# The last batch's second half of queries in two blocks of 128, and its first half's square and last sum on GpSimd

## The chip, the cores and the metric

The kernel runs on one core of a Trainium2 chip. The metric is the device time of one execution in microseconds (us), the median of the runs. The engines are TensorE (PE, with its weight loads as PEld), VectorE (DVE), ScalarE (ACT), GpSimd (POOL) and SyncE, whose queue (SP) issues nearly all transfers.

## The reference

One layer with adaptive layer norm, for `x` of 8 batches, 512 tokens and 128 channels, in float32. `mod` is made from a condition vector and gives a shift, a scale and a gate for each of the two halves (`ga` and `gb` are kept at least 0.25 from zero):

```python
h = _layernorm(x) * (1 + ca) + sa
f = h @ W + b                                  # attention: queries, keys, values are all f
e = einsum('bsd,btd->bst', f, f) + clip(|s - t|, 0, 10) * 0.01
x = x + ga * einsum('bst,btd->bsd', softmax(e), f)
h = _layernorm(x) * (1 + cb) + sb
xr, xk = mixes of h with the token before it (mu_r, mu_k)
r = sigmoid(xr @ W_r.T);  k = square(relu(xk @ W_k.T))
x = x + gb * r * (k @ W_v.T)
```

## The kernel before

Every engine has its instruction stream written out by hand, and semaphores join them. A batch has 512 tokens: `NT` = 4 blocks of 128 on the partitions. Step `t` of the main loop does the attention of batch `t`, the first layer norm of later batches, and the channel mix of batches `t-1` and `t-2`, so that five streams overlap. PSUM is eight banks: `E` (`scores0` to `scores3`), `O` (`pv0`, `pv1`), `A` (`bank_a`) and `C` (`bank_c`).

In step `LAST` = 7 no later batch is left to overlap with, so the work goes by halves of the queries (two blocks each). What follows is the order around the change.

- **Attention of batch 7.** PE sums `pT` times `ftok` over four key blocks for two query blocks into `bank_a` (half 0), then for two into `pv1` (half 1); a column of ones gives the softmax's sum. For each half DVE takes the reciprocal `rl` (L675), adds the scaled result to `xs` (L679, one instruction a block), takes statistics (L487) and merges them (L493) into `mv`. POOL makes `rstd` from them (L250, L252). DVE then normalizes half 0 and half 1 into `xn2` (L513), after the statistics of both.
- **On PE after that:** `k` and `r` of batch 6 (L776, L727), the transposes of half 0 (`last_h2T`), `v` of batch 6 (`v_of`), the transposes of half 1, and then for batch 7 by halves: `k` 0, `r` 0, `k` 1, `v` 0, `r` 1, `v` 1.
- **On ACT:** four `u` (L463, the share of the token before), and for each half `krT` (relu, L362), `kaT` (square, L365) and the tanh for `r` (L372).
- **On DVE:** `xkT` and `xrT` by halves (L689, L695). Between `xkT` 1 and `xrT` 1 stands the gated product `gv` of batch 6 (L537). Then for each half of batch 7 `last_gv` (L537) and the sum into `ys` (L706).
- **On POOL:** `wv_g`, the weights of `v` times the batch's gate (L302), and the sum `ys` of batch 6 (L306), which waits for `gv` of batch 6.
- **On SP:** the store of batch 6 (L231, 256 KB) once POOL has its `ys`, then the stores of the two halves of batch 7 (L234, 128 KB each), in that order, each waiting for its sum.

Of the kernel before, what the change touches and what calls it, by code (L numbers as in the profile page):

```python
# [21 lines left out]
def adaln_attention_channelmix_kernel(  # L22
# [26 lines left out]
    with ExitStack() as ctx:  # L49
# [6 lines left out]
        def sem(name):  # L56
            return ctx.enter_context(nc.semaphore(name))
# [140 lines left out]

        F0 = (A, C)

        block = ctx.enter_context(nc.Block())

        @block.sync
        def _(sp):
            def tokens(dram, b, js):
                return dram[b].rearrange("(j p) d -> p j d", p=P)[:, js.start:js.stop]

            for h in range(2):
                sp.dma_start(xs[:, 0, 2 * h:2 * h + 2], tokens(x, 0, blocks(h))).then_inc(x0_in[h], 16)

            sp.dma_start(wm[:, 2 * D:], wmod[:, 2 * D:]).then_inc(wmod_in, 16)
            sp.dma_start(wa[:], attn_w).then_inc(wa_in, 16)
            sp.dma_start(b_col, attn_b.rearrange("(p a) -> p a", a=1)).then_inc(wa_in, 16)
            sp.dma_start(xs[:, 1], tokens(x, 1, range(NT))).then_inc(x1_in, 16)
            for n, dram in enumerate((w_r, w_k, w_v)):
                sp.dma_start(ffn_w[:, n], dram).then_inc(w_in, 16)
            for column, dram in ((mu_r_col, mu_r), (mu_k_col, mu_k)):
                sp.dma_start(column, dram.rearrange("(p a) -> p a", a=1)).then_inc(w_in, 16)
            sp.dma_start(xs[:, 2], tokens(x, 2, range(NT))).then_inc(x2_in, 16)

            sp.wait_ge(dve_gate, 2)
            sp.dma_start(gate_dram, gate[:].rearrange("b g d -> b (g d)")).then_inc(gate_out, 16)
            sp.wait_ge(gate_out, 16)
            sp.dma_start(gates[:, 1:].rearrange("p b g d -> p (b g d)"),
                         gate_dram[1:].rearrange("(a b) n -> a (b n)", a=1).to_broadcast(
                             [P, 2 * (B - 1) * D])).then_inc(gates_in, 16)
            for b in range(3, B):
                sp.dma_start(xs[:, b], tokens(x, b, range(NT))).then_inc(x_rest_in, 16)
            for b in range(LAST):
                sp.wait_ge(pool_y, b + 1)  # L230
                sp.dma_start(tokens(out, b, range(NT)), ys[:, b]).then_inc(stored, 16)  # L231
            for h in range(2):
                sp.wait_ge(dve_y, h + 1)
                sp.dma_start(tokens(out, LAST, blocks(h)), ys[:, LAST, 2 * h:2 * h + 2]).then_inc(stored, 16)  # L234
            sp.wait_ge(stored, 16 * (B + 1))

        @block.gpsimd
        def _(pool):
# [32 lines left out]

            def rstd2_of(b):
                at_least(pool, act_xn2, 2 * b)
                for n in (2 * b, 2 * b + 1):
                    if b < LAST:
                        rstd(blocks(n % 2), n, mv2, ve2, nm2, rstd2, sh2, dve_mv2, pool_ve2, 2 * n, pool_rstd2, pool_sh2)
                    else:
                        rstd_only(blocks(n % 2), n, mv2, ve2, rstd2, dve_mv2, pool_ve2, 2 * LAST + n, pool_rstd2)

            def mix_columns():  # L280

# [29 lines left out]
            for t in STEPS:  # L311
# [4 lines left out]
                if t + 2 < B:  # L316
# [2 lines left out]
                    at_least(pool, act_xn, t + 1)  # L319
                    rstd1_of(t + 2)  # L320
                if t == LAST:
                    gated_wv(LAST - 1)
                if is_mixed(t - 2):
                    add_mix(t - 2)
# [4 lines left out]
                    pool.tensor_tensor(fT_lo[:], fT[:], fT_hi[:].bitcast(F32), ALU.subtract).then_inc(pool_fT_lo, 1)  # L329
                if 0 <= t:  # L330
                    rstd2_of(t)
            gated_wv(LAST)
            add_mix(LAST - 1)

        @block.scalar
        def _(act):
# [126 lines left out]
                    act.activation(u[:, LAST, m, h * H + 1:h * H + H + 1], bank_of[h][:, 0:H], ACT.Identity,  # L463
                                   scale=before[:, m, LAST:], bias=modT[:, LAST, 2:3]).then_inc(act_u, 1)
            for h in range(2):
                squared_relu(LAST + h, half(h), O[h][:, 0:H])
                tanh(LAST + h, half(h), E[h][:, 0:H])

        @block.vector
        def _(dve):  # L470
# [35 lines left out]
                block_stats(b, range(NT), st1, dve_st1)  # L506
                merged_stats(range(NT), st1, mv1, dve_st1, dve_mv1, NT * b)

            def normalize(dst, b, h, mv, rs, s_rstd, n, done):

                dve.wait_ge(s_rstd, n + 1)
                for j in blocks(h):
                    ins = dve.tensor_scalar(dst[:, j], xs[:, b, j], mv[:, j, 0:1], rs[:, j:j + 1],  # L513
                                            ALU.subtract, ALU.mult)
                ins.then_inc(done, 1)
# [29 lines left out]
            dve.tensor_scalar(silu[:], silu2[:], 0.5, None, ALU.mult).then_inc(dve_silu, 1)  # L545
            dve.wait_ge(x0_in[1], 16)
            stats(0, blocks(1), st1, mv1, dve_st1, dve_mv1, 2)
            normalize(xn, 0, 0, mv1, rstd1, pool_rstd1, 0, dve_xn0)

            md = O[1][:].rearrange("p (m r b) -> p b m r", m=4, b=B)[:, :, :, 0]  # L550

# [3 lines left out]
                dve.tensor_scalar(modT[:, :, m + 1:m + 2], md[:, :, m + 1:m + 2], 1.0, None, ALU.add).then_inc(dve_mod, 1)  # L555

            modulation(0)
            normalize(xn, 0, 1, mv1, rstd1, pool_rstd1, 1, dve_xn0)

            dve.wait_ge(act_absd, 1)  # L560
            dve.tensor_scalar(bias[:], absd[:], float(MAX_DISTANCE), SCALE, ALU.min, ALU.mult).then_inc(dve_bias, 1)
# [48 lines left out]
            for t in STEPS:  # L610
# [56 lines left out]
                if 0 <= t:  # L667
                    at_least(dve, dve_x1, NT * t)
                    at_least(dve, pool_ve2, 4 * t)
                    at_least(dve, dve_mv2, 2 * t)  # L670
                    for h in range(2):

                        ob = pv_bank(t, h)[:, 0:2 * (D + 1)].rearrange("p (j d) -> p j d", j=2)
                        dve.wait_ge(pe_pv, 2 * t + h + 1)
                        dve.reciprocal(rl[:, 2 * h:2 * h + 2], ob[:, :, D]).then_inc(dve_rl, 1)  # L675
                        dve.wait_ge(dve_rl, 2 * t + h + 1)
                        for j in range(2):
                            n = 2 * h + j
                            dve.scalar_tensor_tensor(xs[:, t, n], ob[:, j, 0:D], rl[:, n:n + 1], xs[:, t, n],  # L679
                                                     ALU.mult, ALU.add).then_inc(dve_x1, 1)  # L680
                        dve.wait_ge(dve_x1, NT * t + 2 * h + 2)
                        stats(t, blocks(h), st2, mv2, dve_st2, dve_mv2, NT * t + 2 * h)

            normalize(xn2, LAST, 0, mv2, rstd2, pool_rstd2, 2 * LAST, dve_last_xn2)
            normalize(xn2, LAST, 1, mv2, rstd2, pool_rstd2, 2 * LAST + 1, dve_last_xn2)
            def last_mixed_for_k(h):
                dve.wait_ge(act_u, 2 * (LAST + h) + 1)
                dve.wait_ge(pe_k, LAST)
# [9 lines left out]
            last_mixed_for_k(0)  # L698
            last_mixed_for_r(0)
            last_mixed_for_k(1)  # L700
            gated_v(LAST - 1, slice(0, S), v_bank(LAST - 1)[:])
            last_mixed_for_r(1)
            for h in range(2):
                gated_v(LAST + h, half(h), O[h][:, 0:H])
                dve.wait_ge(dve_gv, LAST + h + 1)
                dve.tensor_tensor(ys[:, LAST, 2 * h:2 * h + 2], xs[:, LAST, 2 * h:2 * h + 2],  # L706
                                  last_gv[:, half(h)].rearrange("p (j d) -> p j d", j=2), ALU.add).then_inc(dve_y, 1)

        @block.tensor
        def _(pe):  # L710
# [106 lines left out]
                    pe.matmul(E[i][:, half(h)], ones_r[rows], nmx_row[rows, 2 * h:2 * h + 2].rearrange("p j s -> p (j s)"),  # L817
                              start=False, stop=True, skip_group_check=True).then_inc(pe_shift, 1)

            def pv_of_half(h, ks):  # L820
                if h == 1:
                    pe.wait_ge(dve_gv, LAST - 1)
                for k in ks:
                    pe.wait_ge(act_exp, NT * LAST + NT * h + k + 1)
                    for j in range(2):
                        mm = pe.matmul(pv_bank(LAST, h)[:, j * (D + 1):(j + 1) * (D + 1)], pT[:, k, blk(2 * h + j)],  # L826
                                       ftok[:, k], start=(k == 0 and j == 0), stop=(k == NT - 1),
                                       skip_group_check=True)
                if k == NT - 1:
                    mm.then_inc(pe_pv, 1)  # L830

            def last_step():
# [92 lines left out]


            def last_h2T(h):
                pe.wait_ge(dve_last_xn2, h + 1)
                each_block(blocks(h), lambda j: E[h][:, blk(j % 2)], lambda j: xn2[:, j], ident[:], pe_h2T, True)
                if h == 1:  # L930
                    pe.wait_ge(act_tanh, LAST)
                each_block(blocks(h), lambda j: F0[h][:, blk(j % 2)], lambda j: xn2[:, j], ident[:], pe_h2T_for_r, True)
# [7 lines left out]
                each_block(blocks(h), lambda j: E[h][:, blk(j % 2)], lambda j: xrT[:, blk(j)], wrT, pe_r)  # L940

            def last_v(h):
                pe.wait_ge(act_ka, LAST + h + 1)
                pe.wait_ge(pool_wv, LAST + 1)
                each_block(blocks(h), lambda j: O[h][:, blk(j % 2)], lambda j: kaT[:, blk(j)], wv_g[:], pe_v)

            last_h2T(0)
            v_of(LAST - 1)
# [1 line left out]
            last_k(0)  # L950
            last_r(0)
            last_k(1)
            last_v(0)
            last_r(1)
            last_v(1)


# [24 lines left out]
```

## Time and profile before

| | |
|---|---|
| median of 2 runs | 117.83 us (117.69 to 117.98) |
| the profiled execution | 117.74 us, span 115.9 us, granted TensorE clock 0.995 |
| busy share of the span | PE 93%, PEld 75%, DVE 78%, ACT 73%, POOL 49% |
| chain that ended last, by engine | PE 85%, DVE 5%, DMA 3%, ACT 2%, issue 2%, POOL 1% |
| PV of batch 7's half 1 on PE ends | 105.3 us |
| DVE's last instruction ends | 113.7 us |

The busy shares are means over the whole span. The change lies in its last 13 us, where each engine works on one batch alone, and there the order of time in the rows below says more than the shares. "Chain" is the work followed back from the last instruction, at each step to what released it.

### The profile page before, as it was taken

The numbers are of one execution on the slowest core, as the hardware profiler recorded it, in microseconds if no ns is written. First come the engines' busy times: TensorE is split into PE (matmuls) and PEld (weight loads), VectorE is DVE, ScalarE is ACT, GpSimd is POOL, SyncE is SP. The second block draws the span as 40 slices with busy tenths as digits, with TensorE's granted clock in tenths as the row PEclk, the third lists the DMA queues.
The fourth block names the chain that finished last, engine by engine and source line by source line (L and its number), as shares of the span: only waits on it lengthen the run. The fifth ranks groups of instructions, "written<-read, shape, count | busy, mean of one in ns | idle before, by whom it ended". The sixth has DMA issues, their size and how long they took to land.

```text
span 115.9 us, 2294 instructions
## 1 busy us (share of the span) xinstructions
PE 108.3 (93%) x695; PEld 87.2 (75%) x695; DVE 90.1 (78%) x331; ACT 84.9 (73%) x171; POOL 56.9 (49%) x128
## 2 busy tenths in 40 slices
PE   4969999998999999999999999999999999899980
PEld 4545759884978598878888788869786988787960
DVE  5686983889569978797969966997598577978672
ACT  3355669658988897879797888789778837843870
POOL 5325058731684098507970598139830684143340
PEclk9999999999999999999999999999999999999998
DMA  2960099600000003000300021000300030011006
GB/s 78 260 161 1 3 315 305 156 2 0 3 0 0 0 8 90 0 3 0 90 6 0 0 62 28 0 0 6 90 0 3 0 99 0 0 52 38 0 0 181
DMA packets 9963, 5.91 MB, mean 51 GB/s; under 512 B 848, under 2 KB 9696, under 8 KB 9952
## 3 DMA queue, kind: packets, MB, share of 16 engines
q1 hardware_dynamic: 9792, 5.65, 17.1%
q10 hardware_dynamic: 160, 0.14, 0.4%
q8 instruction: 5, 0.08, 0.3%
q14 instruction: 6, 0.05, 0.1%
HBM read 3.68 MB, written 2.11 MB: 50 GB/s over the span
## 4 chain that ended last, share of the span: by engine, by line
PE 85%; DVE 5%; DMA 3%; ACT 2%; issue 2%; POOL 1%; SPq 0%; DVEq 0%
PE pv L918 22%; PE scores L853 7%; PE scores L858 7%; PE bank_a L790 6%; PE scores L859 6%; PE pv L727 6%; PE bank_c L727 5%; PE bank_a L776 4%; PE bank_a L725 3%; DMA xs<-in_L_attn_x_dram 3%; PE pv L725 3%; PE bank_c L725 2%; PE bank_a L826 2%; PE scores L904 2%; PE pv L826 2%
## 5 line engine op out<-in xcount | busy, mean ns | idle before, releaser
L918 PEld LDWEIGHTS pv<-ftok,pT 128*128 128x128 f32 x224 | 26.0, 191 | 3.8 <-issue 3.7
L918 PE MATMUL pv<-ftok,pT 128*128 128x129 f32 x224 | 26.5, 276 | 0.0
L583 DVE CUSTOM_DVE_ANT_0 scores<-scores,bias 128x512 f32<-128x512 f32 x32 | 21.3, 715 | 6.6 <-PE scores L859 6.6
L342 ACT ACTIVATE xn<-xs,sh,rstd 128x128 f32<-128x128 f32 x56 | 23.9, 497 | 2.3 <-POOL sh L263 2.2
L261 POOL TENSOR_TENSOR rstd<-ve,neg_half 128x2 f32<-128x2 f32 (+1 forms) x21 | 16.9, 805 | 1.8
L258 POOL TENSOR_SCALAR ve<-mv 128x2 f32<-128x2 f32 (+1 forms) x21 | 4.0, 192 | 26.3 <-DVE mv L493 25.2
L487 DVE BATCH_NORM_STATS2 st<-xs 128x6 f32<-128x128 f32 x64 | 14.8, 282 | 1.4 <-DMA xs<-in_L_attn_x_dram 0.8
L357 ACT ACTIVATE pT<-scores 128x512 f32<-128x512 f32 x28 | 14.5, 602 | 1.8 <-PE scores L904 1.8
L853 PE MATMUL scores<-fT_hi 128*128 128x512 f32 x32 | 13.3, 414 | 0.0
L306 POOL TENSOR_TENSOR ys<-xs,gv 128x512 f32<-128x512 f32 x7 | 9.0, 1279 | 8.2 <-DVE gv L537 8.2
L858 PE MATMUL scores<-fT_hi,fT_lo 128*128 128x512 f32 x32 | 12.6, 393 | 0.0
L859 PE MATMUL scores<-fT_lo,fT_hi 128*128 128x512 f32 x32 | 12.6, 393 | 0.0
L405 ACT ACTIVATE u<-bank_c,modT,before 128x512 f32<-128x512 f32 x14 | 10.3, 777 | 2.1 <-PE bank_c L725 1.7
L727 PEld LDWEIGHTS bank_c<-ffn_wT,xrT 128*128 128x128 f32 x56 | 7.4, 192 | 3.3 <-issue 3.3
L329 POOL TENSOR_TENSOR fT_lo<-fT,fT_hi 128x512 fp32r<-128x512 f32 x7 | 8.9, 1270 | 1.4 <-ACT fT_hi L353 1.4
L679 DVE SCALAR_TENSOR_TENSOR xs<-pv,rl,xs 128x128 f32<-128x128 f32 x30 | 9.1, 347 | 0.5
L348 ACT ACTIVATE hT<-pv,modT 128x512 f32<-128x512 f32 x7 | 5.4, 775 | 4.1 <-PE pv L725 4.1
L675 DVE RECIPROCAL rl<-pv 128x2 f32<-128x2 f32 x15 | 2.5, 168 | 7.5 <-PE pv L918 6.5
L790 PE MATMUL bank_a<-hT,wa 128*128 128x512 f32 x14 | 7.8, 640 | 0.4 <-DVE ftok L589 0.2
L727 PE MATMUL pv<-wv_g,kaT 128*128 128x128 f32 x56 | 8.1, 285 | 0.0
L493 DVE BATCH_NORM_AGGREGATE mv<-st 128x2 f32<-128x6 f32 x64 | 7.9, 165 | 0.0
L362 ACT ACTIVATE krT<-bank_a 128x512 f32<-128x512 f32 x6 | 3.6, 599 | 5.7 <-PE bank_a L776 5.7
(132 smaller groups left out, 209.5 us busy)
## 6 DMA issues: line engine op xcount, KB each, us to landing
xs<-in_L_attn_x_dram SPq DMA_DIRECT2D x7, 256.0 KB, 5.8
out_dram<-ys SPq DMA_DIRECT2D x7, 256.0 KB, 2.3
gates<-gate_dram SPq DMA_DIRECT2D x1, 896.0 KB, 4.9
xs<-in_L_attn_x_dram SPq DMA_DIRECT2D x2, 128.0 KB, 2.8
wm<-in_L_wmod_dram SPq DMA_DIRECT2D x1, 256.0 KB, 3.7
out_dram<-ys SPq DMA_DIRECT2D x2, 128.0 KB, 2.1
wm<-in_L_wmod_dram ACTq DMA_DIRECT2D x1, 128.0 KB, 3.2
wa<-in_L_attn_W_dram SPq DMA_DIRECT2D x1, 64.0 KB, 2.8
```

What stands on the lines that cost most here:

```text
L261: pool.tensor_tensor(rs[:, js], ve[:, js], neg_half[:, js], ALU.pow).then_inc(s_rstd, 1)
L342: ins = act.activation(dst[:, j], xs[:, b, j], ACT.Identity, scale=rs[:, j:j + 1], bias=sh[:, j:j + 1])
L357: act.activation(pT[:, i], E[i][:], ACT.Exp).then_inc(act_exp, 1)
L405: act.activation(u[:, b, m, cols.start + 1:cols.stop + 1], src, ACT.Identity, scale=before[:, m, b:b + 1], bias=modT[:, b, 2:3]).then_inc( ...
L487: dve.bn_stats(st[:, j], xs[:, b, j]).then_inc(s_st, 1)
L583: dve.tensor_tensor_reduce(E[i][:], E[i][:], bias[:, (NT - 1 - i) * P:(NT - 1 - i) * P + S], 1.0, LOWEST, ALU.add, ALU.max, mx[:, i:i + 1] ...
L727: mm = pe.matmul(dst(j), lhsT(j), rhs, start=True, stop=True)
L790: pe.matmul(A[:], wa[:], hT[:], start=True, stop=True).then_inc(pe_fT, 1)
L853: pe.matmul(E[i][:], fT_hi[:, blk(i)], fT_hi[:], start=True, stop=False)
L858: pe.matmul(E[i][:], fT_lo[:, blk(i)], fT_hi[:], start=False, stop=False)
L859: pe.matmul(E[i][:], fT_hi[:, blk(i)], fT_lo[:], start=False, stop=True).then_inc(pe_scores, 1)
L918: mm = pe.matmul(O[h][:, j * (D + 1):(j + 1) * (D + 1)], pT[:, k, blk(2 * h + j)], ftok[:, k], start=(k == 0 and j == 0), stop=(k == NT - ...
```

## The change

The second half of batch 7's queries is taken in two blocks. `LAST_PARTS` has blocks 0 and 1, block 2 and block 3, with PV banks `bank_a`, `pv1` and `scores2`; the reciprocal, the sum, the statistics, `rstd` and the normalization follow the three parts. At the end, POOL makes `kaT` of half 0 (a product of `krT` with itself) instead of ACT, and POOL instead of DVE makes the sum `ys` of half 0; a second tile `last_wv_g` for batch 7 is written earlier in the program. PE takes `r` 1 ahead of `v` 0. DVE takes `xrT` 1 ahead of batch 6's `gv`, and its last product stays in PSUM (`pv1`). SP stores half 1 ahead of half 0.

```diff
+        LAST_PARTS = (range(0, 2), range(2, 3), range(3, 4))
+        def last_pv_bank(n):
+            return (A, O[1], E[2])[n]
...
-            for h in range(2):
-                sp.wait_ge(dve_y, h + 1)
+            for h, done in ((1, dve_y), (0, pool_last_y)):
+                sp.wait_ge(done, 1)
                 sp.dma_start(tokens(out, LAST, blocks(h)), ys[:, LAST, 2 * h:2 * h + 2]).then_inc(stored, 16)
...
+                else:
+                    for i, js in enumerate(LAST_PARTS):
+                        rstd_only(js, 2 * LAST + i, mv2, ve2, rstd2, dve_mv2, pool_ve2, 4 * LAST + i, pool_rstd2)
...
                 if t == LAST:
+                    pool.tensor_tensor(last_wv_g[:], wvT, gates[:, LAST, 1], ALU.mult).then_inc(pool_last_wv, 1)
                     gated_wv(LAST - 1)
...
-            gated_wv(LAST)
+            pool.wait_ge(act_relu, LAST + 1)
+            pool.wait_ge(pe_v, LAST)
+            pool.tensor_tensor(kaT[:, half(0)], krT[:, half(0)], krT[:, half(0)], ALU.mult).then_inc(pool_last_ka, 1)
             add_mix(LAST - 1)
+            pool.wait_ge(dve_gv, LAST + 1)
+            pool.tensor_tensor(ys[:, LAST, 0:2], xs[:, LAST, 0:2], last_gv[:, half(0)].rearrange("p (j d) -> p j d", j=2),
+                               ALU.add).then_inc(pool_last_y, 1)
...
-                squared_relu(LAST + h, half(h), O[h][:, 0:H])
+                act.wait_ge(pe_k, LAST + h + 1)
+                act.activation(krT[:, half(h)], O[h][:, 0:H], ACT.Relu).then_inc(act_relu, 1)
+            act.wait_ge(act_relu, LAST + 2)
+            act.wait_ge(pe_v, LAST)
+            act.activation(kaT[:, half(1)], krT[:, half(1)], ACT.Square).then_inc(act_ka, 1)
+            for h in range(2):
                 tanh(LAST + h, half(h), E[h][:, 0:H])
...
+                    for i, js in enumerate(LAST_PARTS if t == LAST else (blocks(0), blocks(1))):
...
+            for i, js in enumerate(LAST_PARTS):
+                normalize(xn2, LAST, js, mv2, rstd2, pool_rstd2, 2 * LAST + i, dve_last_xn2)
...
             last_mixed_for_k(1)
+            last_mixed_for_r(1)
             gated_v(LAST - 1, slice(0, S), v_bank(LAST - 1)[:])
-            last_mixed_for_r(1)
...
+            gated_v(LAST, half(0), O[0][:, 0:H])
+            dve.wait_ge(pe_v, LAST + 2)
+            dve.wait_ge(act_tanh, LAST + 2)
+            dve.scalar_tensor_tensor(O[1][:, 0:H], last_th_r[:, half(1)], 1.0, O[1][:, 0:H], ALU.add,
+                                     ALU.mult).then_inc(dve_gv, 1)
+            dve.wait_ge(dve_gv, LAST + 2)
+            dve.tensor_tensor(ys[:, LAST, 2:4], xs[:, LAST, 2:4], O[1][:, 0:H].rearrange("p (j d) -> p j d", j=2),
+                              ALU.add).then_inc(dve_y, 1)
...
             last_k(1)
+            last_r(1)
             last_v(0)
-            last_r(1)
             last_v(1)
```

DVE, from the PV of half 1 to the first normalization, before:

```order
L675 RECIPROCAL rl<-pv1 128x2 [waits pe_pv]
L679 SCALAR_TENSOR_TENSOR xs<-pv1,rl,xs 128x128 [waits dve_rl]
L679 SCALAR_TENSOR_TENSOR xs<-pv1,rl,xs 128x128
L487 BN_STATS st2<-xs 128x6 [waits dve_x1]
L487 BN_STATS st2<-xs 128x6
L493 BN_AGGR mv2<-st2 128x2 [waits dve_st2] x2
L513 TENSOR_SCALAR xn2<-xs,mv2,rstd2 128x128 [waits pool_rstd2]
```

and now:

```order
L696 RECIPROCAL rl<-pv1 128x1 [waits pe_pv]
L699 SCALAR_TENSOR_TENSOR xs<-pv1,rl,xs 128x128 [waits dve_rl]
L507 BN_STATS st2<-xs 128x6 [waits dve_x1]
L513 BN_AGGR mv2<-st2 128x2 [waits dve_st2]
L696 RECIPROCAL rl<-scores2 128x1 [waits pe_pv]
L699 SCALAR_TENSOR_TENSOR xs<-scores2,rl,xs 128x128 [waits dve_rl]
L507 BN_STATS st2<-xs 128x6 [waits dve_x1]
L513 BN_AGGR mv2<-st2 128x2 [waits dve_st2]
L533 TENSOR_SCALAR xn2<-xs,mv2,rstd2 128x128 [waits pool_rstd2]
```

One group of pairs became two groups of single blocks, and every instruction of a group waits for the one ahead of it; the first normalization still stands behind both.

DVE from `xkT` 1 to its end, before (`gv` is batch 6, `last_gv` batch 7):

```order
L689 SCALAR_TENSOR_TENSOR xkT<-scores1,now,u 128x256 [waits pe_k,act_u]
L537 SCALAR_TENSOR_TENSOR gv<-th_r,scores3 128x512 [waits pool_y,act_tanh,pe_v]
L695 SCALAR_TENSOR_TENSOR xrT<-bank_c,now,u 128x256 [waits pe_r,act_u]
L537 SCALAR_TENSOR_TENSOR last_gv<-last_th_r,pv0 128x256 [waits act_tanh,pe_v]
L706 TENSOR_TENSOR ys<-xs,last_gv 128x256 [waits dve_gv]
```

and now:

```order
L710 SCALAR_TENSOR_TENSOR xkT<-scores1,now,u 128x256 [waits pe_k,act_u]
L716 SCALAR_TENSOR_TENSOR xrT<-bank_c,now,u 128x256 [waits pe_r,act_u]
L557 SCALAR_TENSOR_TENSOR gv<-th_r,scores3 128x512 [waits pool_y,act_tanh,pe_v]
L557 SCALAR_TENSOR_TENSOR last_gv<-last_th_r,pv0 128x256 [waits act_tanh,pe_v]
L729 SCALAR_TENSOR_TENSOR pv1<-last_th_r,pv1 128x256 [waits act_tanh,pe_v]
```

Batch 6's `gv` moved behind `xrT` 1, which waits for the last `u` of ACT.

POOL's last instructions now, where before the sum of batch 6 (`ys<-xs,gv`) stood behind the last `wv_g` and was the last:

```order
L260 TENSOR_TENSOR rstd2<-ve2,neg_half 128x1 [waits pool_ve2]
L344 TENSOR_TENSOR kaT<-krT 128x256 [waits pe_v,act_relu]
L315 TENSOR_TENSOR ys<-xs,gv 128x512 [waits dve_gv]
L347 TENSOR_TENSOR ys<-xs,last_gv 128x256 [waits dve_gv]
```

The sum of batch 6 stands between the two new instructions on half 0 of batch 7.

## Rows read from the trace of the kernel before

**Rows 1.** Chain of waits, last pieces: start us, us, engine, tile, line.

```profile
108.10 0.89 PE scores L727 x8
...
110.39 0.70 PE pv L936 x2
111.09 0.67 PE pv L727 x4
111.76 0.45 PE scores L727 x4
112.20 0.56 PE pv L727 x4
...
112.79 0.43 DVE last_gv L537
...
113.25 0.42 DVE ys L706
```

**Rows 2.** Windows of the end: busy us by engine, clock, DMA share, GB/s.

```profile
112.20:113.20 1.00, 0.55 (x5) 0.36 (x4) 0.85 (x3) 0.38 (x1) 0.08 (x1) 1.00 0.00 0
113.20:114.20 1.00, 0.00 (x0) 0.00 (x0) 0.43 (x2) 0.00 (x0) 0.00 (x0) 1.00 0.98 274
114.20:115.20 1.00, 0.00 (x0) 0.00 (x0) 0.00 (x0) 0.00 (x0) 0.00 (x0) 0.79 0.90 250
```

**Rows 3.** Timeline of SP: issues of batch 6's store and of the last store.

```profile
112.31 0.37 SPq L231 DMA_DIRECT2D out_dram<-ys  x1
...
113.70 0.37 SPq L234 DMA_DIRECT2D out_dram<-ys  x1
```

**Rows 4.** Timeline of DVE around the second half's statistics: start, us, line, tiles.

```profile
104.76 0.30 DVE L493 BATCH_NORM_AGGREGATE mv<-st 128x2 f32<-128x6 f32 x2
105.34 0.17 DVE L675 RECIPROCAL rl<-pv 128x2 f32<-128x2 f32 x1 [0.28 <-PE pv L826]
105.55 0.61 DVE L679 SCALAR_TENSOR_TENSOR xs<-pv,rl,xs 128x128 f32<-128x128 f32 x2
106.19 0.49 DVE L487 BATCH_NORM_STATS2 st<-xs 128x6 f32<-128x128 f32 x2
106.60 0.30 DVE L493 BATCH_NORM_AGGREGATE mv<-st 128x2 f32<-128x6 f32 x2
106.82 0.57 DVE L513 TENSOR_SCALAR xn<-xs,mv,rstd 128x128 f32<-128x128 f32 x2
107.99 0.60 DVE L513 TENSOR_SCALAR xn<-xs,mv,rstd 128x128 f32<-128x128 f32 x2 [0.60 <-POOL rstd L252]
```

**Rows 5.** Page, part 5: the same DVE operations over the program, mean of one.

```profile
L487 DVE BATCH_NORM_STATS2 st<-xs 128x6 f32<-128x128 f32 x64 | 14.8, 282 | 1.4 <-DMA xs<-in_L_attn_x_dram 0.8
...
L679 DVE SCALAR_TENSOR_TENSOR xs<-pv,rl,xs 128x128 f32<-128x128 f32 x30 | 9.1, 347 | 0.5
...
L493 DVE BATCH_NORM_AGGREGATE mv<-st 128x2 f32<-128x6 f32 x64 | 7.9, 165 | 0.0
```

**Rows 6.** Groups of POOL by form: busy us, mean ns.

```profile
L306 POOL TENSOR_TENSOR ys<-xs,gv 128x512 f32<-128x512 f32 x7 | 9.0, 1279 | 8.2 <-DVE gv L537 8.2
...
L302 POOL TENSOR_TENSOR wv_g<-ffn_wT,gates 128x128 f32<-128x128 f32 x8 | 3.7, 460 | 3.9 <-PE pv L727 2.8 <-PE scores L727 1.1
```

**Rows 7.** Timeline of ACT, DVE and POOL around batch 6's gated product.

```profile
99.98 0.46 POOL L302 TENSOR_TENSOR wv_g<-ffn_wT,gates 128x128 f32<-128x128 f32 x1 [2.79 <-PE pv L727]
...
109.71 0.56 ACT L463 ACTIVATE u<-bank_c,modT,before 128x256 f32<-128x256 f32 x1
109.85 0.48 DVE L689 SCALAR_TENSOR_TENSOR xkT<-scores,now,u 128x256 f32<-128x256 f32 x1 [0.39 <-ACT u L463]
110.16 0.38 ACT L362 ACTIVATE krT<-pv 128x256 f32<-128x256 f32 x1
110.25 0.68 DVE L537 SCALAR_TENSOR_TENSOR gv<-th_r,scores 128x512 f32<-128x512 f32 x1
...
111.01 1.28 POOL L306 TENSOR_TENSOR ys<-xs,gv 128x512 f32<-128x512 f32 x1 [1.48 <-DVE gv L537]
```

More of the change, by code:

```diff
@@ L121, in adaln_attention_channelmix_kernel @@
         wv_g = sb("wv_g", [P, D])
+        last_wv_g = sb("last_wv_g", [P, D])
         th_r = sb("th_r", [P, S])
@@ L158, in adaln_attention_channelmix_kernel @@
         pe_h2T_for_r = sem("pe_h2T_for_r")
+        pool_last_wv, pool_last_ka, pool_last_y = (sem(n) for n in ("pool_last_wv", "pool_last_ka", "pool_last_y"))
         act_xn2, pe_h2T, act_u, dve_xk, dve_xr, pool_one_less, pool_mix = (
@@ L273, in rstd2_of @@
                 at_least(pool, act_xn2, 2 * b)
-                for n in (2 * b, 2 * b + 1):
-                    if b < LAST:
+                if b < LAST:
+                    for n in (2 * b, 2 * b + 1):
                         rstd(blocks(n % 2), n, mv2, ve2, nm2, rstd2, sh2, dve_mv2, pool_ve2, 2 * n, pool_rstd2, pool_sh2)
-                    else:
-                        rstd_only(blocks(n % 2), n, mv2, ve2, rstd2, dve_mv2, pool_ve2, 2 * LAST + n, pool_rstd2)
+                else:
+                    for i, js in enumerate(LAST_PARTS):
+                        rstd_only(js, 2 * LAST + i, mv2, ve2, rstd2, dve_mv2, pool_ve2, 4 * LAST + i, pool_rstd2)
             def mix_columns():
@@ L507, in stats1, with normalize @@
                 merged_stats(range(NT), st1, mv1, dve_st1, dve_mv1, NT * b)
-            def normalize(dst, b, h, mv, rs, s_rstd, n, done):
+            def normalize(dst, b, js, mv, rs, s_rstd, n, done):
                 dve.wait_ge(s_rstd, n + 1)
-                for j in blocks(h):
+                for j in js:
                     ins = dve.tensor_scalar(dst[:, j], xs[:, b, j], mv[:, j, 0:1], rs[:, j:j + 1],
@@ L547, in _ @@
             stats(0, blocks(1), st1, mv1, dve_st1, dve_mv1, 2)
-            normalize(xn, 0, 0, mv1, rstd1, pool_rstd1, 0, dve_xn0)
+            normalize(xn, 0, blocks(0), mv1, rstd1, pool_rstd1, 0, dve_xn0)
             md = O[1][:].rearrange("p (m r b) -> p b m r", m=4, b=B)[:, :, :, 0]
@@ L557, in _ @@
             modulation(0)
-            normalize(xn, 0, 1, mv1, rstd1, pool_rstd1, 1, dve_xn0)
+            normalize(xn, 0, blocks(1), mv1, rstd1, pool_rstd1, 1, dve_xn0)
             dve.wait_ge(act_absd, 1)
@@ L670, in _ @@
                     at_least(dve, dve_mv2, 2 * t)
[L671 to L678, printed above, removed]
+                    for i, js in enumerate(LAST_PARTS if t == LAST else (blocks(0), blocks(1))):
+                        ob = (last_pv_bank(i) if t == LAST else O[i])[:, 0:len(js) * (D + 1)].rearrange(
+                            "p (j d) -> p j d", j=len(js))
+                        dve.wait_ge(pe_pv, 2 * t + i + 1)
+                        dve.reciprocal(rl[:, js.start:js.stop], ob[:, :, D]).then_inc(dve_rl, 1)
+                        dve.wait_ge(dve_rl, 2 * t + i + 1)
+                        for j, n in enumerate(js):
                             dve.scalar_tensor_tensor(xs[:, t, n], ob[:, j, 0:D], rl[:, n:n + 1], xs[:, t, n],
                                                      ALU.mult, ALU.add).then_inc(dve_x1, 1)
[L681 to L685, printed above, removed]
+                        dve.wait_ge(dve_x1, NT * t + js.stop)
+                        stats(t, js, st2, mv2, dve_st2, dve_mv2, NT * t + js.start)
+            for i, js in enumerate(LAST_PARTS):
+                normalize(xn2, LAST, js, mv2, rstd2, pool_rstd2, 2 * LAST + i, dve_last_xn2)
             def last_mixed_for_k(h):
@@ L700, in _ @@
             last_mixed_for_k(1)
+            last_mixed_for_r(1)
             gated_v(LAST - 1, slice(0, S), v_bank(LAST - 1)[:])
-            last_mixed_for_r(1)
[L703 to L707, printed above, removed]
+            gated_v(LAST, half(0), O[0][:, 0:H])
[6 more added lines that the diff above has]
+                              ALU.add).then_inc(dve_y, 1)
         @block.tensor
@@ L818, in shift_of_half, with last_pv @@
                               start=False, stop=True, skip_group_check=True).then_inc(pe_shift, 1)
-            def pv_of_half(h, ks):
-                if h == 1:
+            def last_pv(i, ks):
+                if i == 1:
                     pe.wait_ge(dve_gv, LAST - 1)
                 for k in ks:
-                    pe.wait_ge(act_exp, NT * LAST + NT * h + k + 1)
-                    for j in range(2):
-                        mm = pe.matmul(pv_bank(LAST, h)[:, j * (D + 1):(j + 1) * (D + 1)], pT[:, k, blk(2 * h + j)],
+                    pe.wait_ge(act_exp, NT * LAST + NT * min(i, 1) + k + 1)
+                    for j, n in enumerate(LAST_PARTS[i]):
+                        mm = pe.matmul(last_pv_bank(i)[:, j * (D + 1):(j + 1) * (D + 1)], pT[:, k, blk(n)],
                                        ftok[:, k], start=(k == 0 and j == 0), stop=(k == NT - 1),
@@ L839, in last_step @@
                 pe.wait_ge(dve_ftok, LAST + 1)
-                pv_of_half(0, range(NT - 1))
+                last_pv(0, range(NT - 1))
                 shift_of_half(1)
-                pv_of_half(0, range(NT - 1, NT))
-                pv_of_half(1, range(NT))
+                last_pv(0, range(NT - 1, NT))
+                last_pv(1, range(NT))
+                last_pv(2, range(NT))
                 k_of(LAST - 1)
@@ L927, in last_h2T @@
             def last_h2T(h):
-                pe.wait_ge(dve_last_xn2, h + 1)
-                each_block(blocks(h), lambda j: E[h][:, blk(j % 2)], lambda j: xn2[:, j], ident[:], pe_h2T, True)
+                for j in blocks(h):
+                    pe.wait_ge(dve_last_xn2, (1, 1, 2, 3)[j])
+                    mm = pe.transpose(E[h][:, blk(j % 2)], xn2[:, j], ident[:])
+                mm.then_inc(pe_h2T, 1)
                 if h == 1:
@@ L942, in last_v @@
             def last_v(h):
-                pe.wait_ge(act_ka, LAST + h + 1)
-                pe.wait_ge(pool_wv, LAST + 1)
-                each_block(blocks(h), lambda j: O[h][:, blk(j % 2)], lambda j: kaT[:, blk(j)], wv_g[:], pe_v)
+                if h == 0:
+                    pe.wait_ge(pool_last_ka, 1)
+                    pe.wait_ge(pool_last_wv, 1)
+                else:
+                    pe.wait_ge(act_ka, LAST + 1)
+                each_block(blocks(h), lambda j: O[h][:, blk(j % 2)], lambda j: kaT[:, blk(j)], last_wv_g[:], pe_v)
             last_h2T(0)
```

## The prediction, made before the result was known

> **What bounds the kernel now.** I read the chain of waits first, then the windows after its end, then each engine's timeline there. The chain is PE nearly everywhere, so the page's shares suggest that only PE counts. The change touches the last 13 us alone, and there its pieces run through `k`, `v`, `r`, `v` of batch 7 on PE and end with DVE's last sum at 113.25 + 0.42 = 113.67 [rows 1]. But the span ends at 115.9, so 2.2 us lie behind that. In the windows the DMA engines move nothing until 113.20, are 0.98 busy for the next microsecond and 0.90 for the one after, to about 115.1 [rows 2]. The two windows hold 274 + 250 KB, which is the 524 KB of three stores: batch 6 (256 KB in the page's unit) and the halves of batch 7 (128 each). So the end is one unbroken drain of 1.9 us, and it begins 0.9 us after the issue of batch 6's store at 112.31 [rows 3]. The last store, issued at 113.70, would by itself have data moving at 114.6 and, with 131 KB at 274 KB per us, be done at 115.1 too. **Two chains end together:** batch 6's `gv`, POOL's sum and store; and PE's last `v`, DVE's sum and store. A gain needs both to be shorter; a loss needs one to be longer.
>
> **The second half's statistics.** Before, DVE starts the second half when its PV is done, at 105.34, having waited 0.28 for it, and the first normalization follows at 106.82, so a pair takes 1.48 [rows 4]. Now two groups of one block come. The first can start when the first half's merge has been issued: 104.76 plus the 0.22 from merge to next instruction (106.60 to 106.82), which is 104.98. What one block saves over a pair is the second instruction of each kind: 0.26 on the sum (0.61 for two, 0.35 for one) and 0.13 on the merge (0.30 and 0.165) [rows 4, 5]. From the reciprocal to the sum remains 0.21, from there to the statistics 0.64 - 0.26 = 0.38, then the statistics' own 0.28 and a 0.03 wait, then 0.22 - 0.13 = 0.09: 1.0 a group. Two groups end at 106.98, so the first normalization and all behind it come **0.16 later**. PV of the last block is no later than the old 105.34, and the second group starts only at 105.98; it isn't waited for. Bounds: a group between half a pair (0.74) and a whole pair (1.48) gives -0.36 to +1.12. I stay at 1.0, since the dependent steps are in the rows one by one.
>
> What the split is to gain is `xn2` of the last blocks. Before, it waited 0.60 for `rstd` and ended at 108.59 [rows 4]. But PE was then still in `v` of batch 6, until 108.10 + 0.89 = 108.99 [rows 1]. The transposes of half 1 are behind that in PE's order, before and now. So even an earlier `xn2` gains nothing: 0.40 was spare, and PE itself now comes 0.16 later through half 0. A slower `rstd` (three pairs of POOL instructions for two) lies under the same cover.
>
> **Batch 6's product and its store.** `gv` went at 110.25, 0.40 after `xkT` 1 [rows 7]. Now `xrT` 1 stands ahead of it and waits for ACT's last `u`: 109.71 + 0.56 + 0.16 = 110.43. With 0.03 to start and again 0.40 from one mix to `gv`, `gv` goes at 110.86, **0.61 later**: 0.16 from above and 0.45 from the order. Queued behind `gv` is POOL's sum (111.01 to 111.62) and behind that the store: 112.31 to 112.92, and data from 113.81. Nothing fills this hole, since the other stores come later still. The drain of 1.9 us then ends at 115.7 instead of 115.1.
>
> **POOL's new work.** `last_wv_g` (0.46) goes into a wait of 2.79 before the next `wv_g` [rows 7], so it costs nothing; without that cover it would delay `v` of batch 6 by 0.46. The old last `wv_g` is gone, also off the path. The square of half 0 starts 0.08 after `krT`: 110.16 + 0.16 + 0.38 + 0.08 = 110.78. No row shows 256 columns on POOL; 128 cost 0.46 and 512 cost 1.28 [rows 6], and between them on a line lies 0.73. I take that, as both ends are the same operation. It ends at 111.51, just ahead of the 111.62 at which POOL can start batch 6's sum. At 1.28 it would end at 112.06 and push that store another 0.5 us. Batch 7's sum on POOL follows 112.90 and ends about 113.7.
>
> **The end of batch 7.** PE does the same pieces in another order: 0.67 + 0.45 + 0.56 after `k` 1 [rows 1], now `r` first, so that its wait for `xrT` 1 is not longer (it's ready near 110.95, `k` 1 ends at 111.25) and `v` 0 finds its square done. ACT loses a square and DVE a sum, both off the path. DVE's last sum ends at 113.67 + 0.17. Its product in PSUM I price as the same two instructions, 0.43 and 0.42; up to 0.1 more would hide behind batch 6's drain. Half 1's store goes at 113.87, and half 0's is queued behind it by 0.37, its issue, at 114.24; alone it would be done at 114.24 + 0.9 + 0.48 = 115.6, just inside the drain.
>
> The Trainium skill, "DMA: Bandwidth & Descriptors", section "Anatomy of one DMA", states a cost per transfer of about 2.0 us plus its bytes by 436 GB/s, fitted on the other issuing path. By that the end hangs on the last issue alone, 2.3 us behind it: 116.0 before (the span says 115.9) and 0.54 later now, 118.3 where the sum below says 118.35. The unbroken DMA windows are why I go by the drain.
>
> **Sum.** +0.16 (statistics) + 0.45 (order of `gv`) = +0.61, all else covered. Against the profiled execution (117.74) that is 118.35; against the median of the runs (117.83), 118.44. I say **118.4**.
>
> **Rivals.**
> - *The split pays.* A single block's group costs half a pair. Then everything on PE comes 0.36 earlier, but `gv` still stands behind `xrT` 1: -0.36 + 0.45 = +0.09, so 117.9. For it: DVE waited 0.28 for PV. Against: the dependent steps in the rows. Chance 0.2.
> - *The square is long.* POOL takes near 1.28 for 256 columns; batch 6's sum starts at 112.14, the store comes 1.1 late: 118.95. With groups of a whole pair it is 119.4. Chance 0.12 for both.
> - *Slower by over 2%: POOL's three last instructions stretch beside DVE.* They stand in one line from 110.78 (0.73, 1.28, 0.73, so 2.74), and SP waits for the last. At twice the length the line ends at 116.3, the last store at 117.6, 2.5 late: 120.3. It passes 2% (2.36 us) at about 1.9 times. Against it: POOL's sum at 111.01 lasted 1.28 beside DVE's product, as its mean does [rows 6, 7]. Chance 0.04. The Trainium skill, "SBUF — State Buffer", section "Who interferes with whom", says that a DVE instruction with two SBUF inputs blocks a GpSimd one that reads SBUF. By that rule the stretch stays out, as DVE's new last instructions have one input in PSUM each; no row tests it.
> - *Faster by over 2%* needs 2.36 us out of the last 13, while both ending chains keep their work: 0.01.
>
> **How the numbers follow.** The forecast (118.1 to 118.75) has the remaining 0.63. The range takes in the rival below and the long square above: 117.8 to 119.0. 2% is about what a measurement of this kernel can tell from no change. Every case but one lies within it: faster 0.01, within 0.95, slower 0.04.
>
> **What would show it.** In the changed profile: the first normalization near 107.0; PE's transposes of half 1 not earlier than 108.9; `gv` of batch 6 behind `xrT` 1, near 110.9; batch 6's store at about 112.9; DMA windows without a gap from 113.8 to 115.7. I am wrong if batch 6's store is issued before 112.5, if the drain has a hole (then the last issue rules), or if POOL's square runs past 111.6.

## The result, and the profile after

| | median | ratio of the change to before |
|---|---|---|
| before | 117.77 us | |
| changed | 118.31 us | 1.0054 (95% interval 1.0034 to 1.0074) |

The change costs 0.5 us by the medians and 0.6 by the ratio, against 0.6 predicted; that is within 2%, but clear of the noise. The spans of the two profiled executions differ by less (116.1 and 115.9), because the changed kernel's execution happened to come to batch 7's PV 0.43 earlier. (In four runs below whose code is the same as before up to that point, it lies anywhere from 103.12 to 104.23.) So times in the tail are compared from one common point, the start of DVE's first reciprocal `rl` of batch 7: at 103.51 before and 103.08 after. Before, that line, DVE's sum of half 0 and the issue of half 0's store were:

```profile
103.51 0.17 DVE L675 RECIPROCAL rl<-bank_a 128x2 f32<-128x2 f32 x1 [0.70 <-PE bank_a L826]
...
112.25 0.42 DVE L706 TENSOR_TENSOR ys<-xs,last_gv 128x256 f32<-128x256 f32 x1
...
112.73 0.51 SPq L234 DMA_DIRECT2D out_dram<-ys  x1
```

DVE's timeline of the changed kernel around the statistics, as in [rows 4]:

```profile
103.08 0.17 DVE L696 RECIPROCAL rl<-bank_a 128x2 f32<-128x2 f32 x1 [0.70 <-PE bank_a L852]
...
104.33 0.30 DVE L513 BATCH_NORM_AGGREGATE mv<-st 128x2 f32<-128x6 f32 x2
104.55 0.13 DVE L696 RECIPROCAL rl<-pv 128x1 f32<-128x1 f32 x1
104.72 0.35 DVE L699 SCALAR_TENSOR_TENSOR xs<-pv,rl,xs 128x128 f32<-128x128 f32 x1
105.10 0.30 DVE L507 BATCH_NORM_STATS2 st<-xs 128x6 f32<-128x128 f32 x1
105.44 0.18 DVE L513 BATCH_NORM_AGGREGATE mv<-st 128x2 f32<-128x6 f32 x1
105.53 0.13 DVE L696 RECIPROCAL rl<-scores 128x1 f32<-128x1 f32 x1
...
106.52 0.83 DVE L533 TENSOR_SCALAR xn<-xs,mv,rstd 128x128 f32<-128x128 f32 x3
107.63 0.35 DVE L533 TENSOR_SCALAR xn<-xs,mv,rstd 128x128 f32<-128x128 f32 x1 [0.28 <-POOL rstd L260]
```

A group of one block takes 0.98 (104.55 to 105.53), and none waits for PE. The first normalization starts 3.44 after the common point, where it was 3.31. The last `xn` is done at 107.98, and PE comes to it, behind `v` of batch 6, only at 108.70 (the chain):

```profile
107.80 0.89 PE scores L753 x8
108.70 0.23 PE scores L957 x2
...
110.79 0.47 PE scores L753 x4
111.26 0.45 PE pv L753 x4
111.70 0.01 issue
111.71 0.73 PE pv L753 x4
112.44 0.02 issue
112.46 0.44 DVE pv L729
112.90 0.02 issue
112.92 0.42 DVE ys L732
```

Timelines of DVE and POOL for batch 6's product and the last sums, as in [rows 7], and of SP for the stores, as in [rows 3]:

```profile
109.55 0.48 DVE L710 SCALAR_TENSOR_TENSOR xkT<-scores,now,u 128x256 f32<-128x256 f32 x1 [0.39 <-ACT u L478]
110.01 0.48 DVE L716 SCALAR_TENSOR_TENSOR xrT<-bank_c,now,u 128x256 f32<-128x256 f32 x1
110.41 0.68 DVE L557 SCALAR_TENSOR_TENSOR gv<-th_r,scores 128x512 f32<-128x512 f32 x1
...
110.33 0.61 POOL L344 TENSOR_TENSOR kaT<-krT 128x256 f32<-128x256 f32 x1 [2.73 <-ACT krT L482]
111.16 1.27 POOL L315 TENSOR_TENSOR ys<-xs,gv 128x512 f32<-128x512 f32 x1 [0.23 <-DVE gv L557]
112.54 0.72 POOL L347 TENSOR_TENSOR ys<-xs,last_gv 128x256 f32<-128x256 f32 x1
...
112.46 0.37 SPq L239 DMA_DIRECT2D out_dram<-ys  x1
...
113.37 0.37 SPq L242 DMA_DIRECT2D out_dram<-ys  x1
...
113.79 0.49 SPq L242 DMA_DIRECT2D out_dram<-ys  x1
```

From the common point, `gv` went from 6.74 to 7.33 and batch 6's store from 8.80 to 9.38. The last issue went from 10.19 to 10.71, though DVE's last sum ends only 0.10 later (10.16 to 10.26): half 0's store now stands behind half 1's. And half 0's sum itself is a microsecond later: POOL has it done at 10.18, where DVE had it at 9.16, with the store issued at 9.22. So both stores of batch 7 now go at the very end.

Windows of the end, columns as in [rows 2]:

```profile
112.30:113.30 1.00, 0.12 (x2) 0.00 (x0) 0.97 (x3) 0.00 (x0) 0.86 (x2) 1.00 0.00 0
113.30:114.30 1.00, 0.00 (x0) 0.00 (x0) 0.04 (x1) 0.00 (x0) 0.00 (x0) 1.00 0.89 254
114.30:115.30 1.00, 0.00 (x0) 0.00 (x0) 0.00 (x0) 0.00 (x0) 0.00 (x0) 0.56 0.95 265
115.30:116.10 0.80, 0.00 (x0) 0.00 (x0) 0.00 (x0) 0.00 (x0) 0.00 (x0) 0.50 0.02 6
```

Again some 524 KB in one stretch of 1.9 us. From the common point it ends at 12.25, where it was 11.6.

### The profile page after: what moved, and what is told of

It is laid out like the page before. It is cut to its first block, busy times and chain, and to the rows that moved or that the text cites. A ratio compares the mean times of both kernels' runs of the same rounds, so it can differ in the third digit from the quotient of the medians.

```text
span 116.1 us, 2296 instructions
## 1 busy us (share of the span) xinstructions
PE 108.1 (93%) x695; PEld 87.3 (75%) x695; DVE 90.1 (78%) x331; ACT 84.5 (73%) x170; POOL 58.8 (51%) x132
## 4 chain that ended last, share of the span: by engine, by line
PE 85%; DVE 6%; issue 2%; ACT 2%; POOL 1%; DVEq 0%; POOLq 0%
PE pv L945 22%; PE scores L880 7%; PE scores L885 7%; PE bank_a L816 6%; PE scores L886 6%; PE pv L753 6%; PE bank_c L753 5%; PE bank_a L802 4%; PE bank_a L751 3%; PE pv L751 3%; PE bank_c L751 2%; PE bank_a L852 2%; PE scores L931 2%; PE bank_c L746 2%; PE pv L920 1%
## 5 line engine op out<-in xcount | busy, mean ns | idle before, releaser
L880 PE MATMUL scores<-fT_hi 128*128 128x512 f32 x32 | 13.2, 414 | 0.0
L885 PE MATMUL scores<-fT_hi,fT_lo 128*128 128x512 f32 x32 | 12.6, 393 | 0.0
L886 PE MATMUL scores<-fT_lo,fT_hi 128*128 128x512 f32 x32 | 12.6, 393 | 0.0
L696 DVE RECIPROCAL rl<-pv 128x2 f32<-128x2 f32 (+1 forms) x15 | 2.5, 166 | 7.2 <-PE pv L945 6.5
L753 PE MATMUL bank_c<-ffn_wT,xrT 128*128 128x128 f32 x56 | 7.4, 275 | 0.0
```

Of the source, the lines that this page charges most:

```text
L753: mm = pe.matmul(dst(j), lhsT(j), rhs, start=True, stop=True)
L880: pe.matmul(E[i][:], fT_hi[:, blk(i)], fT_hi[:], start=True, stop=False)
L885: pe.matmul(E[i][:], fT_lo[:, blk(i)], fT_hi[:], start=False, stop=False)
L886: pe.matmul(E[i][:], fT_hi[:, blk(i)], fT_lo[:], start=False, stop=True).then_inc(pe_scores, 1)
```

## The experiments

All were timed in five rounds against the kernel before. The table has the measured ratios, and from each trace, in us from the first reciprocal of batch 7: the issue of batch 6's store, the last issue, the end of the DMA windows (to about 0.05) and of the span.

| kernel | ratio (95%) | batch 6's store | last issue | DMA end | span end |
|---|---|---|---|---|---|
| before | 1 | 8.80 | 10.19 | 11.6 | 12.4 |
| changed | 1.0054 (1.0034 to 1.0074) | 9.38 | 10.71 | 12.25 | 13.0 |
| before, `xrT` 1 ahead of `gv` | 1.0046 (1.0024 to 1.0069) | 9.26 | 10.33 | 12.05 | 12.9 |
| before, split alone | 1.0008 (0.999 to 1.0025) | 8.93 | 10.31 | 11.7 | 12.6 |
| changed, half 0's store on ACT | 1.0063 (1.0027 to 1.01) | 9.39 | 10.29 | 12.2 | 13.1 |
| changed, no split | 1.0041 (1.0023 to 1.0058) | 9.25 | 10.58 | 12.1 | 12.9 |
| changed, `gv` first again | 1.008 (1.0052 to 1.0109) | 9.12 | 10.97 | 12.5 | 13.3 |
| changed, `gv` early in halves | 1.0035 (1.0009 to 1.006) | 8.58 | 10.72 | 12.2 | 13.1 |
| changed, last product in SBUF | 1.0055 (1.003 to 1.0079) | 9.37 | 10.90 | 12.4 | 13.2 |
| before, `gv` early in halves | 1.0014 (0.9983 to 1.0046) | 7.99 | 10.19 | 11.6 | 12.4 |
| before, last half in blocks | 1.0019 (0.9977 to 1.006) | 8.80 | 10.07 | 11.6 | 12.5 |
| before, both of these | 0.9973 (0.995 to 0.9997) | 8.00 | 10.07 | 11.2 | 12.1 |

**One part alone: the order of `gv`.**

```diff
-            gated_v(LAST - 1, slice(0, S), v_bank(LAST - 1)[:])
             last_mixed_for_r(1)
+            gated_v(LAST - 1, slice(0, S), v_bank(LAST - 1)[:])
```

> The kernel before with one edit: DVE takes xrT of half 1 ahead of batch 6's gated product. Theory of the drain: gv goes 0.45 us later, so do POOL's sum and batch 6's store; the last store keeps its issue, yet the end of the DMA windows moves by 0.45: ratio to before 1.004. Rival (the end hangs on the last store's own issue): batch 6's store is later but the end stays, ratio 1.000.

Measured: batch 6's store 0.46 later, the end 0.45 later, ratio 1.0046; 1.000 lies outside the interval. The last issue came 0.14 later too, which the expectation didn't have. DVE's and POOL's timelines of this run say why:

```profile
112.05 0.78 DVE L706 TENSOR_TENSOR ys<-xs,last_gv 128x256 f32<-128x256 f32 x1
112.75 0.41 DVE L537 SCALAR_TENSOR_TENSOR last_gv<-last_th_r,pv 128x256 f32<-128x256 f32 x1
...
111.26 1.28 POOL L306 TENSOR_TENSOR ys<-xs,gv 128x512 f32<-128x512 f32 x1 [1.93 <-DVE gv L537]
```

DVE's sum of half 0 takes 0.78 instead of 0.42, and ends 0.29 after POOL's sum does (111.26 + 1.28 = 112.54), as if it had waited for POOL; a run below tests this. Even so, 0.14 is less than the lower bound of the loss (0.0024 of 117.5 is 0.28), so the last issue doesn't explain it. The drain, which begins and ends 0.45 later, does.

**One part alone: the split.** The edit takes over `LAST_PARTS`, the three PV banks, the statistics, `rstd` and normalization by parts, and nothing behind them:

```diff
+        LAST_PARTS = (range(0, 2), range(2, 3), range(3, 4))
...
-                    for h in range(2):
+                    for i, js in enumerate(LAST_PARTS if t == LAST else (blocks(0), blocks(1))):
```

> The kernel before with the split alone: PV, reciprocal, statistics and rstd of the last half in two blocks, everything behind as before. Theory: first normalization 0.13 to 0.16 later, PE's transposes of half 1 still right behind v of batch 6, both ending chains 0.13 to 0.16 later: ratio 1.0013. Rival (the split pays, and what follows it in the change eats the gain): the transposes of half 1 come 0.2 to 0.4 earlier, ratio 0.997 to 0.998.

Measured: 1.0008, batch 6's store 0.13 later, and the last `xn` again idle until PE has done `v` of batch 6. The total can't tell the expected 1.0013 from no effect, but its interval (from 0.999) excludes the rival's 0.997 to 0.998.

**One part taken out: the split.**

```diff
-        LAST_PARTS = (range(0, 2), range(2, 3), range(3, 4))
+        LAST_PARTS = (range(0, 2), range(2, 4))
```

> The changed kernel without the split: the second half's statistics as a pair in two PV blocks of one bank, all else of the change kept. Theory: the first normalization 0.13 to 0.16 earlier than in the changed kernel, and with it gv, batch 6's store and the end: ratio to before 1.004. Rival (the split pays): slower than the changed kernel by 0.2 to 0.4 us, ratio 1.007 to 1.009.

Measured: 1.0041; in the trace the first normalization is back at 3.31, `gv` goes at 7.20 instead of 7.33 and the store at 9.25 instead of 9.38. The interval excludes the rival's 1.007, but the total alone can't tell this kernel from the changed one; the 0.13 is read from the traces, where the two runs agree on it.

**The last issue made earlier.**

```diff
-            for h, done in ((1, dve_y), (0, pool_last_y)):
-                sp.wait_ge(done, 1)
-                sp.dma_start(tokens(out, LAST, blocks(h)), ys[:, LAST, 2 * h:2 * h + 2]).then_inc(stored, 16)
+            sp.wait_ge(dve_y, 1)
+            sp.dma_start(tokens(out, LAST, blocks(1)), ys[:, LAST, 2:4]).then_inc(stored, 16)
...
+            act.wait_ge(pool_last_y, 1)
+            act.dma_start(out[LAST].rearrange("(j p) d -> p j d", p=P)[:, 0:2], ys[:, LAST, 0:2]).then_inc(stored, 16)
```

> The changed kernel with one edit: the store of half 0 is issued from ACT's queue as soon as POOL has its sum, so it no longer stands 0.42 behind half 1's store in SP's queue. Theory of the drain: batch 6's store still starts it, so the end moves by less than 0.1: ratio to before 1.005. Rival (last issue): the end comes 0.42 earlier, ratio 1.002.

Measured: the last issue at 10.29 instead of 10.71, the end of the DMA windows where it was; 1.0063 (1.0027 to 1.01) excludes 1.002.

**Both chains shorter, and each alone.** If the kernel before ends with two chains at once, shortening one gains nothing and both together do. Batch 6's product and sum go in halves, the first half into DVE's 0.39 of idle time ahead of `xkT` 1 [rows 7]; and batch 7's last half goes by single blocks. `gated_v6(h, done)` is `gated_v` of batch 6 for 256 columns; `v` of block 3 goes to `scores2`; block 2 is stored from SP, block 3 from ACT.

```diff
+            gated_v6(0, dve_gv6)
             last_mixed_for_k(1)
-            gated_v(LAST - 1, slice(0, S), v_bank(LAST - 1)[:])
+            gated_v6(1, dve_gv)
             last_mixed_for_r(1)
...
+            for j in range(2):
+                dve.wait_ge(pe_v, LAST + 2 + j)
+                dve.scalar_tensor_tensor(last_gv[:, blk(2 + j)], last_th_r[:, blk(2 + j)], 1.0, (O[1], E[2])[j][:, 0:P], ALU.add,
+                                         ALU.mult).then_inc(dve_gv, 1)
+            for j in range(2):
+                dve.wait_ge(dve_gv, LAST + 2 + j)
+                dve.tensor_tensor(ys[:, LAST, 2 + j], xs[:, LAST, 2 + j], last_gv[:, blk(2 + j)], ALU.add).then_inc(dve_y, 1)
```

> The first of these two edits alone: batch 6's store about 0.8 us earlier, batch 7 as before. Theory of two chains: the last store, issued as before, still needs 0.9 + 0.48 us, so the end moves by less than 0.05, ratio 1.000. Rival (only the drain that batch 6's store begins sets the end): the end comes up to 0.8 earlier, ratio 0.993 to 0.995.

> The second of the two edits alone: batch 7's last half in single blocks, batch 6 as before. Theory of two chains: batch 6's store still begins an unbroken drain of the same bytes, end moves by less than 0.1, ratio 1.000 (0.999 to 1.001). Rival (only the last store sets the end): 0.25 earlier, ratio 0.998.

> The kernel before with both ending chains made shorter. First: batch 6's gated product in halves of 256 columns, the first in DVE's idle time between xrT of half 0 and xkT of half 1, POOL's sum in halves behind them, so that batch 6's store goes about 0.8 us earlier. Second: batch 7's last half in single blocks (v into two banks, product, sum and store by block, the last store from ACT's queue), so that the last store is 64 KB. Theory of two chains: the drain no longer binds and the last store needs 0.24 us less, end about 0.25 earlier, ratio to before 0.998. Rival (the end hangs on the last store's issue plus a fixed time): the issue stays within 0.05, ratio 1.000.

Measured: 1.0014 and 1.0019, neither apart from 1, for the edits alone, and 0.9973 (0.995 to 0.9997) for both. The first total excludes its rival. The second, whose interval begins at 0.9977, still admits its rival's 0.998; and the last issue, expected within 0.05, came 0.12 earlier with both edits, which by itself would make 0.999. So the totals alone don't settle it, and the traces have to: the DMA windows end at 11.6 from the common point before and with either edit, and at 11.2 with both. The windows show which chain ends each. First the early `gv` alone, whose drain breaks up, with the last store by itself after a hole; then both:

```profile
112.50:113.50 1.00, 0.34 (x4) 0.15 (x2) 0.85 (x3) 0.21 (x1) 0.00 (x0) 1.00 0.90 262
113.50:114.25 0.75, 0.00 (x0) 0.00 (x0) 0.26 (x1) 0.00 (x0) 0.00 (x0) 1.00 0.62 175
114.25:114.65 0.40, 0.00 (x0) 0.00 (x0) 0.00 (x0) 0.00 (x0) 0.00 (x0) 1.00 0.00 0
114.65:115.25 0.60, 0.00 (x0) 0.00 (x0) 0.00 (x0) 0.00 (x0) 0.00 (x0) 1.00 0.76 219
```

```profile
112.00:113.00 1.00, 0.36 (x4) 0.17 (x2) 1.00 (x5) 0.24 (x1) 0.00 (x0) 1.00 0.92 261
113.00:113.20 0.20, 0.00 (x0) 0.00 (x0) 0.16 (x1) 0.00 (x0) 0.00 (x0) 1.00 0.04 8
113.20:113.80 0.60, 0.00 (x0) 0.00 (x0) 0.00 (x0) 0.00 (x0) 0.00 (x0) 1.00 0.77 218
113.80:114.40 0.60, 0.00 (x0) 0.00 (x0) 0.00 (x0) 0.00 (x0) 0.00 (x0) 1.00 0.78 219
114.40:115.20 0.80, 0.00 (x0) 0.00 (x0) 0.00 (x0) 0.00 (x0) 0.00 (x0) 1.00 0.00 0
```

In the first the DMA engines rest from 114.25 to 114.65, and the last 128 KB end where they ended before. In the second they end at 114.4, which is 0.35 earlier from the common point. This version is faster than the changed kernel and, just clear of the noise, than the kernel before.

**Undoing `gv`'s order inside the changed kernel.**

```diff
-            last_mixed_for_r(1)
             gated_v(LAST - 1, slice(0, S), v_bank(LAST - 1)[:])
+            last_mixed_for_r(1)
```

> The changed kernel with one edit: DVE takes batch 6's gated product ahead of xrT of half 1 again, as before the change. Theory: POOL's square of half 0 now stands ahead of batch 6's sum, so the sum starts only 0.16 earlier than in the changed kernel, while xrT of half 1 comes 0.54 later and holds up r, which the change put ahead of v, by 0.27; both last stores follow by 0.27 and end the run about 0.1 later: ratio to before 1.005 to 1.007. Rival (the order of gv is the whole loss and can be undone alone): 0.45 earlier, ratio 1.001.

Measured: 1.008, above the range expected, though the interval takes that in, and a little slower than the changed kernel's 1.0054, though the two intervals overlap. The rival's 1.001 is excluded. In the trace batch 6's store gains 0.26 and the last issue loses 0.26, as PE's `r` waits 0.29 for `xrT` 1; the end comes 0.25 later, where 0.1 was expected. The order can't be taken back alone.

**Batch 6's store out of the way in the changed kernel.** `gv` of batch 6 and its sum go in halves here too, `xrT` 1 staying ahead of the second half:

```diff
+            gated_v6(0, dve_gv6)
             last_mixed_for_k(1)
             last_mixed_for_r(1)
-            gated_v(LAST - 1, slice(0, S), v_bank(LAST - 1)[:])
+            gated_v6(1, dve_gv)
```

> The changed kernel with batch 6's gated product and sum in halves, the first halves in DVE's and POOL's idle time ahead of xkT of half 1 and of the square: batch 6's store goes 0.8 us earlier and its drain no longer binds. Theory: what is left of the loss is that both stores of batch 7 are issued at the end, half 0 behind half 1 in SP's queue; the last issue stays, alone it needs 0.9 + 0.48, so the end comes about 0.15 earlier than in the changed kernel and about 0.4 later than before: ratio to before 1.003 to 1.005. Rival (batch 6's store is the whole loss): ratio 1.000 or below.

Measured: 1.0035, within the range expected, though the total can't be told from the changed kernel's; in the trace the end moves by less than 0.05, where 0.15 was expected. The second chain of the changed kernel has no cover behind the first. No run shortens both of its chains at once: that both hold its end is read from this run and the one with the store on ACT, each of which left the end in place.

**The last product in SBUF.**

```diff
-            dve.scalar_tensor_tensor(O[1][:, 0:H], last_th_r[:, half(1)], 1.0, O[1][:, 0:H], ALU.add,
+            dve.scalar_tensor_tensor(last_gv[:, half(1)], last_th_r[:, half(1)], 1.0, O[1][:, 0:H], ALU.add,
```

> The changed kernel with one edit: the last product goes to SBUF as before, so DVE's last sum reads two SBUF tiles while POOL's last sum runs. Theory (from the run with gv's order alone, where such a sum beside POOL's took 0.78 instead of 0.42): DVE's last sum waits for POOL's, ends about 0.3 later, both last stores follow, and the end, which had 0.1 to 0.2 of cover behind the drain, comes 0.1 to 0.2 later: ratio to before 1.006 to 1.007. Rival (no such wait; the stretch there was something else): the sum takes 0.42, ratio 1.005.

The total, 1.0055, doesn't separate the two. The timeline does:

```profile
112.70 0.73 POOL L347 TENSOR_TENSOR ys<-xs,last_gv 128x256 f32<-128x256 f32 x1
113.08 0.63 DVE L732 TENSOR_TENSOR ys<-xs,last_gv 128x256 f32<-128x256 f32 x1
```

The sum took 0.63, to 113.71, which is 0.28 after POOL's end at 113.43. With its input in PSUM, in the changed kernel, it took 0.42 beside the same POOL instruction. The expected 0.3 was 0.2, and the DMA windows end 0.15 later, as expected. Only the place of one tile differs between the two kernels, so it's the second tile in SBUF that stretches the sum; that DVE waits until POOL is done is read from the two ends, 0.29 and 0.28 behind it.

## Why the prediction was right

- **Two chains ending together** was the reading on which all rested. The traces of the three runs on the kernel before show it: either chain shortened alone leaves the end of the DMA windows at 11.6, and both together bring it to 11.2, with 0.3 us off the total. In all rows of the table the DMA end is within 0.15 of the later of two sums: batch 6's store plus 2.8 (0.9 and the drain of 1.9), and the last issue plus 1.4 (1.15 for a last store of 64 KB).
- **The split: +0.16 predicted, +0.13 measured,** with 0.98 a group for my 1.0. The earlier `xn` waits for PE, as said. The rival in which the split pays is excluded by the run with the split alone.
- **The order of `gv`: +0.45 predicted, +0.45 measured** in the run with that part alone (7.19 against 6.74). The prediction and the text ahead of it speak of a wait for ACT's last `u`, but at most 0.06 of it is that wait: from the start of a mix on DVE to the next instruction is 0.40 where nothing is waited for (`xrT` 1 to `gv`, 110.01 to 110.41), and from `xkT` 1 to `xrT` 1 it was 0.46. It is the other mix's own turn that `gv` now stands behind. Together batch 6's store came 0.58 later for a predicted 0.61.
- **POOL's square: 0.73 predicted, 0.61 measured.** It ended 0.22 ahead of batch 6's sum, so the price changed nothing. The 0.73 came from a line between a product of 128 columns and a sum of 512, which the prediction calls the same operation. POOL's last sum, of 256 columns, took 0.72, so the line is right for a sum. Why the square is cheaper is open: it multiplies, and it reads one tile twice.
- **The end of batch 7** was sized a little too kindly, and that this didn't show is luck. I had half 0's store "just inside the drain"; in the trace the DMA share falls to 0.71 in the 0.1 us ahead of 114.9, so the store's data came as the drain ran out, about 1.05 after its issue for my 0.9. With batch 6's store out of the way the end stays. Both chains cost nearly the same, 0.58 by the first store and 0.52 by the last issue; the end moved by 0.65. The sum had this chain at nothing, and it did cost only 0.05 (the DMA end at 12.25, against 12.2 with the store on ACT); a chain 0.2 us longer would have shown in full.
- **GpSimd stretched beside DVE** did not come about: POOL's three instructions took 0.61, 1.27 and 0.72. The Trainium skill's rule, "SBUF — State Buffer", section "Who interferes with whom", by which a DVE instruction with two SBUF inputs and a GpSimd one that reads SBUF shut each other out, agrees with two runs (0.78 and 0.63 for a sum of 0.42; in both GpSimd had begun first, and DVE was held up). The changed kernel keeps out of it by the product in PSUM.
- **The last issue alone** would have forecast the change as well as the drain did. By the Trainium skill's fit, "DMA: Bandwidth & Descriptors", section "Anatomy of one DMA", a last store of 128 KB ends an estimated 2.3 us after its issue: 12.5 before (measured 12.4) and 13.0 changed (13.0). But with the store on ACT the estimate is 12.6 where 13.1 was measured, and with the order of `gv` alone 12.6 where 12.9 was. It is 0.25 to 0.5 short in the three runs in which batch 6's store sets the end.
- **2%** was called about what a measurement of this kernel can tell from no change. The interval of the ratio is 0.2% to either side, so a loss of 0.5% is seen.

So the change brought work forward that nobody waited for (the last `xn2`, and `r` of half 1). It put the gated product of batch 6 behind another mix, half 0's sum behind batch 6's on POOL, and half 0's store behind half 1's.

## What to carry to other kernels

Look behind the last instruction: where a tail of DMA windows has no hole, the end can hang on when the drain began, and the store that began it can belong to an earlier batch. It need not hang on that alone: the kernel before and the changed one both have such a tail, and in both an earlier first store gained nothing. When two chains end together, an edit to one of them shows nothing in the total, so shorten both before judging either. And when an instruction is moved ahead in an engine's order, price it by what stands behind it in that order, not by what it feeds.

## What was not expected of the hardware

A sum of two SBUF tiles on DVE that met a running GpSimd sum took 0.78 and 0.63 instead of 0.42, and ended 0.29 and 0.28 after GpSimd did; with one input in PSUM it took 0.42 beside the same GpSimd sum. A single-column `rstd` on GpSimd still takes 0.55, where two columns take 0.71 in the same trace.
